# Decoder layer on one core: the last batch's half of the third norm moved in VectorE's order

### What does this kernel compute?

```python
def _layernorm(x, eps=1e-05):
    return (x - mean(x)) / sqrt(var(x) + eps)

x = _layernorm(x + attn(x))         # attn: relu(q k^T)^2 v, 16 units a batch; result X1
x = _layernorm(x + xattn(x, ctx))   # 16 heads, softmax with a bias; output projection "op";
                                    # the sum is y2 in X1b, the norm's result is X2
x = _layernorm(x + ffn(x))          # gate picks one of 8 low-rank terms; relu(wi x + lora) -> wo;
                                    # the sum is y3 in X2b, the result XO goes to the output
```

### Which lines change?

`last_x2` is issued at step 10576, right behind y2(15) and ahead of y3(14), where it was issued at step 10708, behind y3(14). No other instruction of VectorE is due between these two steps, and nothing else changes: the same instructions with the same operands and semaphores.

```diff
                             half_out(t)
                     else:
                         centred("d", b, XO, X2b, s_xo)
-                if g == 10708:
+                if g == 10576:
                     last_x2()
                 if g == -793:
                     dve.wait_ge(d_small, 160)
```

### Where does the old version spend its time?

The page is one execution under the profiler, slowest core; times in us unless marked ns, Lnnn a source line. Parts: engine busy times, 40 slices in busy tenths (PEclk is TensorE's granted clock), DMA queues, the critical chain, the costliest instruction groups (busy, mean ns, idle before and its releaser), DMA issues.

```text
span 879.0 us, 20994 instructions
## 1 busy us (share of the span) xinstructions
PE 856.4 (97%) x7194; PEld 686.9 (78%) x7194; DVE 758.8 (86%) x2161; ACT 713.7 (81%) x1948; POOL 588.3 (67%) x762
## 2 busy tenths in 40 slices
PE   8999899999999999999999999999999999999996
PEld 6666577778778787877878787787778778788786
DVE  5868989989898898989889898988989888899953
ACT  5569898898888978888897988889798888878841
POOL 6667877777767776766777676677768676654411
PEclk9999999999999999999999999999999999999999
DMA  6333222122231222222122222312212221222200
GB/s 169 99 61 67 52 53 44 38 42 43 58 71 43 44 52 41 55 58 58 43 44 55 38 55 59 58 44 43 56 37 55 58 58 31 38 56 40 47 13 25
DMA packets 40187, 46.15 MB, mean 53 GB/s; under 512 B 10417, under 2 KB 27313, under 8 KB 40082
## 3 DMA queue, kind: packets, MB, share of 16 engines
q1 hardware_dynamic: 40082, 44.82, 25.4%
HBM read 15.42 MB, written 4.19 MB: 22 GB/s over the span
## 4 chain that ended last, share of the span: by engine, by line
PE 88%; ACT 5%; DVE 3%; SPq 2%; issue 1%; DMA 1%; POOLq 0%; DVEq 0%; POOL 0%; ACTq 0%
PE bank L401 12%; PE bank L297 12%; PE bank L482 10%; PE bank L250 10%; PE bank L414 7%; PE bank L392 7%; PE bank L285 6%; PE bank L286 6%; PE bank L370 3%; ACT P L699 2%; PE bank L351 2%; PE bank L331 2%; PE bank L492 2%; PE bank L376 2%; PE bank L317 1%; ACT STG L621 1%
## 5 line engine op out<-in xcount | busy, mean ns | idle before, releaser
L1167 POOL TENSOR_SCALAR U<-DP,alph 128x512 f32<-128x512 f32 x256 | 193.5, 757 | 123.0 <-DVE NM L919 67.9
L699 ACT ACTIVATE P<-T,NM 128x256 f32<-128x256 f32 x512 | 256.4, 511 | 1.4 <-DVE NM L919 1.3
L1149 POOL TENSOR_TENSOR R<-R 128x512 f32<-128x512 f32 x208 | 221.5, 1065 | 40.0 <-ACT R L645 39.7
L912 DVE SCALAR_TENSOR_TENSOR bank<-DN,alph,bank 128x512 f32<-128x512 f32 x256 | 190.3, 743 | 29.3 <-PE bank L392 27.6
L919 DVE CUSTOM_DVE_ANT_0 T<-bank,U 128x256 f32<-128x256 f32 x512 | 197.0, 422 | 9.5 <-DVE bank L912 0.7
L621 ACT ACTIVATE STG<-bank 128x512 f32<-128x512 f32 x256 | 152.5, 596 | 42.8 <-PE bank L401 41.7
L645 ACT ACTIVATE R<-bank 128x512 f32<-128x512 f32 x248 | 147.2, 597 | 24.9 <-PE bank L286 22.9
L401 PE MATMUL bank<-ident,P 128*128 128x128 f32 x1024 | 156.1, 275 | 5.1 <-ACT STG L621 4.8
L401 PEld LDWEIGHTS bank<-ident,P 128*128 128x128 f32 x1024 | 118.4, 140 | 29.9 <-ACT P L699 13.4
L297 PE MATMUL bank<-R,VS 128*32 128x512 f32 x992 | 118.4, 593 | 0.0
L392 PE MATMUL bank<-QS 128*128 128x256 f32 x512 | 110.4, 297 | 2.3 <-DVE NM L919 1.9
(11 more groups left out here) (183 smaller groups left out, 1854.8 us busy)
## 6 DMA issues: line engine op xcount, KB each, us to landing
QS<-QK SPq DMA_DIRECT2D x384, 64.0 KB, 2.4
XG<-in_x SPq DMA_DIRECT2D x16, 256.0 KB, 3.1
CT<-in_ctxT SPq DMA_DIRECT2D x16, 256.0 KB, 2.9
out<-XO SPq DMA_DIRECT2D x15, 256.0 KB, 2.5
FK<-in_frac SPq DMA_DIRECT2D x16, 128.0 KB, 3.4
STG<-in_wiT SPq DMA_DIRECT2D x2, 512.0 KB, 5.1
STG<-in_woT SPq DMA_DIRECT2D x2, 512.0 KB, 4.1
STG<-in_kT SPq DMA_DIRECT2D x2, 256.0 KB, 4.5
```

What stands on the lines that cost most here:

```text
L699: eng.activation(P[n % NP][:, cs], T[n % NT][:, cs], ACT.Exp, bias=NM[:, n % 8, q:q + 1], scale=-1.0, accum_out=SU[n // 16 % 2][:, q, seat ...
L912: eng.scalar_tensor_tensor(out=L[:, :], in0=dn[:, :], scalar=alph[:, 16 + h:17 + h], in1=L[:, :], op0=ALU.mult, op1=ALU.add).then_inc(s_t1, 1)
L1149: eng.tensor_tensor(r, r, r, ALU.mult).then_inc(s_sqp, 1)
L1167: eng.tensor_scalar(U[n % NU][:, :], dp[:, :], alph[:, h:h + 1], 0.0, ALU.mult, ALU.add).then_inc(s_u, 1)
```

### How long did it take before?

| | |
|---|---|
| median of 3 runs | 880.25 us |
| profiled execution, its own time | 880.8 us |
| its span in the trace | 879.0 us |
| TensorE matmul busy | 856.4 us, 97% |
| VectorE busy | 758.8 us, 86% |
| ScalarE busy | 713.7 us, 81% |
| GpSimd busy | 588.3 us, 67% |
| mean granted TensorE clock | 0.994 |
| chain that ended last | PE 88%, ACT 5%, DVE 3% |

### What happened to the run time?

The changed kernel takes 876.82 us (median of 20 runs, 876.48 to 881.03), the kernel before 880.14 us beside it (20 runs, 878.15 to 881.99).

The account below looks back on a forecast made before the run. TensorE was taken as full up to about 855 us, then idle 1.65 us on the chain that ended last, waiting for VectorE's half of X2(15). 880.25 less 1.75 gave 878.5 us, range 878.1 to 879.1.

Parts of the forecast that it names:

- The half fits into VectorE's idle time: VectorE's wait for ffn_out(14): the 0.38 us half of X2(15) runs there, about 853.85 to 854.25, y3(14) still starting at 855.37.
- The transposes follow the fillers: Transposes of X2(15) on TensorE: start at 855.75 to 855.92 instead of 857.57, 1.65 to 1.82 us earlier, X2L at 857.05 to 857.22.
- VectorE is free just in time for X2L: Ahead of X2L: y3(14) is out of VectorE's way by 857.04 to 857.1, so almost nothing of the gain is lost.
- The way to a slower kernel: Ahead of y3(14): scale and shift 2 us late would slip y3(14) and X2L about 0.9 us, near 881 to 882; slower: 0.03.
- Everything ahead of the tail counts as equal in both kernels: Time before the changed instruction: the forecast took 880.25 us less 1.75 for the tail, with no term for anything earlier.

### Why the prediction missed, though its mechanism held

**The cause of the gain.** The main cause of the measured outcome is that TensorE's idle time of 1.65 us ahead of the transposes of X2(15) is gone, because VectorE makes its half of that norm while it would otherwise wait for ffn_out(14), the end of the ffn of the batch before, and no longer behind y3(14), the sum and statistics that follow ffn_out(14). From the end of the output projection to the last norm's output the kernel took 25.62 us before and 23.79 after, 1.83 us less. With the half put midway, behind the sum and ahead of the statistics, the wait was 0.60 us and the stretch 24.59: the gain goes with the wait. With the gap filled by useless matmuls and nothing made earlier the stretch was 25.64 us, so it is the earlier start that pays. In two more pairs of executions with the old and the new order the stretch differed by 2.02 and 1.66 us, and by 1.82 in both once two groups of 42 matmuls, which take one of two lengths, are set equal. The medians moved by more, 3.3 us at first; the 1.5 us beyond the tail are not explained by it and are taken up below.

**The half fits into VectorE's idle time: right.** It was forecast at 853.85 us, 3.54 us behind the start of ffn_out(14) at 850.31; it started at 851.53, 3.54 us behind 847.99. VectorE then still waited 1.03 us for ffn_out(14), so y3(14), the work behind it, wasn't pushed back: it started 4.99 us behind that point, against 5.06 before.

**The transposes follow the fillers, and X2L (the low part of the transposed X2) with them, 1.65 to 1.82 us earlier: right in kind, and 0.02 us above the upper end in X2L.** Counted from the end of the output projection, they started at 7.26 us before (857.57 - 850.31) and at 5.45 after (853.44 - 847.99), 1.81 us earlier; X2L started 8.56 us behind it before and 6.72 after, 1.84 us earlier.

**VectorE is free just in time for X2L: right.** The aggregates of y3(14) ended at 854.49 + 0.25 = 854.74, ScalarE's X2H at 854.08 + 0.60 = 854.68, and X2L started at 854.71. Both arrive together; by these rows neither a faster transpose nor a shorter y3 alone would bring more, which was not tried.

**The way to a slower kernel, by a late scale and shift that holds VectorE ahead of y3(14), did not occur.** VectorE waited 1.74 us for GpSimd's scale and shift and had 1.03 us left after the half.

**Everything ahead of the tail counts as equal in both kernels: wrong, and this is the step that failed.** The prediction was 878.5 us, with 878.1 to 879.1 as the range: the base of 880.25 us less 1.75 for the tail, and nothing for the time ahead of it. The base held (880.14 us over 20 runs), and so did the tail (1.83 us in the traces). But the medians, 880.14 and 876.82 us, are 3.3 us apart, 1.5 more than the tail gives. The term put at nothing is the start-up, whose course differs from execution to execution. In the profiled pair it gave 2.32 us before the changed instruction had run. Of this, 0.36 us were there at 22 us; 0.81 at 60 us, where in the kernel before TensorE waited 0.35 us for a transfer; and 1.55 us came between 105 and 117 us. There TensorE stood still for 1.4 us in both, and in the kernel before its granted clock then fell from full (2.4 GHz) to half (1.2 GHz) until about 111 us. Over many runs the kernel before spread from 878.0 to 882.7 us and the changed one from 876.3 to 881.0. Three runs of the kernel before within 0.5 us of each other had not shown that spread, and the range of 1 us allowed for none of it.

**Why the medians differ by more than the tail is open.** The first measurement was, it seems, in part luck: 14 of its 20 runs of the changed kernel lay below 877.2 us, and of 12 later ones only four. Measured again, the changed kernel took 877.45 us beside 879.95 of before, 2.50 us apart and still below the predicted range. A copy of the kernel before with the same instructions took 879.41, and the changed kernel lies 1.96 us under it. With the start-up wait at 106 us filled in both, the two orders stood at 879.65 and 877.35 us, 2.30 apart. The three kernels whose tail was not made shorter (the copy, the one with the start-up wait filled, the one with the gap in the tail filled) lay 0.54, 0.30 and 0.50 us under before. The later measurements of the changed and the midway order exceed their tails by 0.67, 0.77 and 0.39 us (2.50 and 2.60 less 1.83, 1.42 less 1.03). Most of this excess also came without a shorter tail, then, so it need not be an effect of the order. 1.83 us (a ratio of 0.9979) lies inside the intervals of the two later measurements of the changed order, 0.9964 to 0.9986 and 0.9965 to 0.9984, but 0.0001 outside that of the first, 0.9962 to 0.9978.

**Whether the change also makes the fall of the clock rarer is open too.** The order of before was profiled with the fall at 107 us and without it, and the midway order with it, so neither order fixes it. Yet the mean granted clock of single runs leans towards the changed order: it was 0.999 or 1.000 in 20 of its 32 runs, and in 18 of 70 runs with the instructions of before. Within the second measurement alone it is 6 of 12 against 12 of 47, too few to decide. The mean is also a blurred sign of lost time, because it counts a fall behind the last matmul, which costs nothing: of the 0.994 in the profiled execution before, some 3.5 us at half clock lie behind 875 us. None of the eight profiled executions had a fall in the tail, where the change removes idle time; three of them had that idle time of 1.65 us.

The Trainium skill has a rule that bears on the fall: in TensorE: Matmul & The Clock Gate, Part 1 (The HAM clock gate), the gate watches how busy the array was on a schedule that is free-running and does not restart with the kernel, so the same kernel can meet it at different phases. The traces agree as far as they go: the same wait of 1.42 to 1.43 us was followed by a fall in two executions and by none in four, and three of these six had already had a fall at 12 us, among them the two. By that rule the 1.55 us would come and go by chance, whatever the order in the tail.

### What carries over to other kernels?

Where an engine works through a list in fixed order, look for an instruction whose operands are ready while the engine idles for something else, and move it in front of that wait; its worth is the idle time of the engine that waits for it, read as the releaser in its row, and here it was had in advance to 0.1 us (1.75 forecast, 1.83 measured in the traces). Before the gain is set against a range, ask how far the kernel's runs themselves spread: compare two traces from a point just ahead of the change, not from the start of the span, and compare the measured gain with the distance between two kernels of the same instructions. Where the forecast is a difference of less than 1%, ask also what lies ahead of the change and whether both kernels really pass it in the same time. Filling a wait with useless matmuls shows whether it is the wait or the start behind it that costs.

### What was not expected of the hardware?

The fall of the granted clock behind a wait of 1.42 us is not reproducible: with the same instructions and the same wait it came in one execution and not in another, and it cost 1.53 to 1.55 us in the two where it came. Both of these had an earlier fall at about 12 us; so had a third, the first profile of the changed kernel, which then kept its full clock at 107 us. The other five had neither. With the wait filled by six fillers, two medians did not move (879.65 against 879.95 us, and 877.35 against 877.45), though the engine's idle time there was gone.

The start-up had another source of difference. VectorE's scaling of the query weights (L1078) waits for their load from memory. In the copy of the kernel before, with the same order of instructions:

```profile
18.82 1.27 DVE L1078 TENSOR_SCALAR STG<-STG,gd 128x512 f32<-128x512 f32 x1 [2.79 <-DMA STG<-in_WqT]
```

And in the second measurement of the changed kernel:

```profile
17.87 1.19 DVE L1078 TENSOR_SCALAR STG<-STG,gd 128x512 f32<-128x512 f32 x1 [1.86 <-DMA STG<-in_WqT]
```

The row begins 0.95 us later in the first and ends 1.03 us later, and 0.92 us of that was still there when ffn_out(14) began (848.90 against 847.98 us). What counts is when the row ends, not when the load lands. In the first profiles of the kernel before and of the changed kernel:

```profile
17.72 1.69 DVE L1078 TENSOR_SCALAR STG<-STG,gd 128x512 f32<-128x512 f32 x1 [1.36 <-DMA STG<-in_WqT]
```

```profile
18.51 0.62 DVE L1078 TENSOR_SCALAR STG<-STG,gd 128x512 f32<-128x512 f32 x1 [2.44 <-DMA STG<-in_WqT]
```

Here the load landed 0.79 us earlier before, but the row took 1.69 us in place of 0.62 and ended 0.28 us later. Why the same instruction took so much longer was not looked into. A delay of a few tenths in the first 20 us is carried to the end of a kernel whose TensorE has nothing to spare. With the transfer at 60 us and the fall, such delays make the profiled executions reach ffn_out(14) at 847.98 to 850.31 us.

Last, the same groups of 42 matmuls came in two lengths in the chains, 4.76 to 4.78 or 4.95 to 4.96 us for ffn_out(14), and 5.04 or 5.22 to 5.23 us for the last 42 of the kernel, in either order of the tail and at a granted clock of 1.00. Such a step of 0.18 us is a tenth of what the change is worth.
